# A linear-attention and expert kernel: the shift behind the sk scans, the last routing steps reordered, the first rows in quarters and the set-up moved

## The chip, the cores and the metric

The kernel runs on one core of a Trainium2 chip. That core has five engines with instruction streams of their own: TensorE (PE), VectorE (DVE), ScalarE (ACT), GpSimd (POOL) and SyncE (SP, which issues most of the DMAs). They meet at semaphores: an instruction can wait until a semaphore has reached a value, and raise one when it ends. The metric is the device time of one execution in microseconds (us); lower is better.

## The reference

4096 tokens (64 sequences of 64) of 256 channels go through two residual steps.

```python
x = x + _wkv(w, u, _layernorm(x), ctx)      # per channel, over the 64 tokens of a sequence
x = x + ffn(_layernorm(x))                  # the best of 8 experts per token

# _wkv without its guards against overflow, for token t of a sequence, k = layernorm(x), v = ctx:
#   y[t] = (p + exp(u + k[t]) * v[t]) / (q + exp(u + k[t]))
#   p    = exp(w) * p + exp(k[t]) * v[t]
#   q    = exp(w) * q + exp(k[t])

def ffn(x):
    logits = x @ router_w.T                              # 8 experts
    top_vals, top_idx = top_k(logits, 2)
    weight, expert = softmax(top_vals)[:, 0], top_idx[:, 0]
    act = silu(x @ gate_w[expert].T) * (x @ up_w[expert].T)   # 176 wide
    return weight * (act @ down_w[expert].T)
```

`p` and `q` are two scans along the tokens: in the kernel `sv` is the scan of exp(k) * v and `sk` the scan of exp(k).

## The kernel before

All of it is one hand-scheduled program. Each engine has its own instruction list, written as functions that a `step` of that engine calls in a fixed order; nothing reorders them. So an instruction that waits holds up everything behind it on its engine.

**Blocks.** The first part runs over 8 blocks (`BLOCKS`) of 512 tokens, in a software pipeline of 12 steps (`STEPS`). Buffers come in pairs, and block t uses half t mod 2. In step s an engine does the head of block s, the scans of block s-1, the division of s-2, logits and row transposes of s-3 and the statistics of s-4 (`active(s, lag)` says whether there is such a block). The way of one block:

- SP loads its rows (`load_rows`, L317), its context columns (`load_ctx`) and later its own columns (`load_columns`); from step 2 on also one expert's weights a step, and it stores finished rows (`store`).
- DVE takes the mean and variance of its rows (`stats1`, L849: four bn_stats, one per 128 tokens, and four bn_aggr); ACT makes 1/sigma of it (`ln1`, `get_rstd1`); DVE makes `nmr` = -mean/sigma (`shift1`, L861, 4 numbers per partition).
- With `rstd1` and `nmr`, ACT normalises three quarters of the rows (`normalise`, L537) and POOL the last (`normalise_last`, L396). PE turns the rows into channels (`to_channels`, L684).
- ACT: `exp_k` (ek = exp k), `exp_ku` (eb = exp(u + k)). POOL: `weigh` (ev = ek * v). DVE: `scan` over ek gives sk, `scan` over ev gives sv (L868, two instructions each, one per 128 channels; the decay stands in PSUM).
- POOL adds eb and sk (`denominator`, L386); ACT inverts the sum by logarithm and exponential (`log_den`, `invert`). PE makes the numerator (`read_out`); DVE multiplies (`divide`, L877); POOL adds the residual (`residual`; of the last block DVE adds the second half, `add_last`).
- PE makes the router's logits (`logits`) and turns the columns back into rows (`rows`, in two halves), ACT moves these out of PSUM (`evacuate`), DVE copies the logits (`keep_logits`) and takes the rows' statistics (`stats2`, L907), ACT makes 1/sigma (`ln2`, `rstd2`), SP stores the rows to DRAM.

DVE's order in a step is stats1, keep_logits, stats2, shift1, the sk scans, divide, the sv scans (L939). ACT's order is start_y, exp_k twice, log_den, ln1, invert, get_rstd1, log_den, exp_ku, invert, exp_ku, normalise, and then evacuations and the second statistics' roots (L547). POOL's is denominator, weigh, normalise_last, residual (L406). PE's is read_out, logits, rows (first half), to_channels, rows (second half) (L694).

**Set-up.** On DVE, `setup_bonus` (needs the load of w and u, L816), `setup_decay` (fills the decay in PSUM from exp(w), L822) and `setup_router` (the centred router, two diagonal matrices of exp(u) for the numerator, and three small tables in bf16, L830). ACT issues the loads of the constants `kc`, of w, u and the router, and makes exp(w) and exp(u) in `exp_wu` behind the first block's normalise. `wait_apart` (L237) waits for the constants too, before the first aggregates.

**Routing.** With all logits there, DVE marks each token's expert (`first_best`, L927, five short instructions over a range of 128-token tiles, each waiting for the one before through `link`), PE counts them (`rank_ps`, `tot_ps`, L714), and a string of short DVE instructions makes each token's slot (L981 to L996: `upto`, `base`, `slot`, `hi_b`, `lo_b`). Slots become lists of token ids by one-hot compares (`at_hi`, `num_hi`, `at_lo`; POOL and ACT make a part of `at_lo`) and a matmul. `first_best` runs over the first 24 tiles in step 9 and over the last 8 at the end; the last block's `stats2` stands between it and L981.

**Experts.** 39 tiles of 128 tokens of one expert each: POOL gathers rows by id (L436), the engines do the expert's three matmuls, POOL scatters the result (L442). This part is not touched.

The lines that decide the order at the end of DVE's block part and of the first block:

```python
            add_last(final)
            keep_logits(late)
            stats2(late)
            keep_logits(final)
            ...
            first_best(NT - 2 * JT, NT)
            stats2(final)
            dve.wait_ge(rank_ready, 1)
            dve.wait_ge(hot_ready, 2)
```

The functions that the diff touches:

## Time and profile before

| | us |
|---|---|
| median of 3 runs | 236.34 (236.08 to 238.09) |
| the profiled execution | 236.46 |
| its span, first to last instruction | 234.4 |

How to read the profile: PE is the matrix engine's matmuls, PEld its weight loads; a name with a q (SPq, ACTq) is an engine's DMA issue. A row of the timeline has the start, the time that the merged instructions took together, engine, line of the kernel, operation, `output<-inputs` by the program's names (buffer numbers left out; `shared` is the tile that holds rows, columns, context and ek), shapes, `xN` for N merged instructions, and in brackets the idle time of that engine just before and what ended it. `issue` there is time in which nothing that the profile shows was waited for. Busy shares over the whole span say little here, as the three parts of the kernel have different limits; rows are read part by part. PEclk is the granted share of TensorE's clock, 1.00 for 2.4 GHz and 0.50 for 1.2 GHz.

### The profile page before, as it was taken

How to read it: one execution, taken by the hardware profiler on the slowest of the kernel's cores; microseconds unless marked ns; L12 is line 12 of the kernel's file. 1: busy time of each engine (PE TensorE's matmuls, PEld its weight loads, DVE VectorE, ACT ScalarE, POOL GpSimd, SP SyncE). 2: the span in 40 equal slices, each digit the busy share in tenths (PEclk: the TensorE clock that was granted, in tenths of full speed). 3: DMA queues.
4: the chain of work that ended last, by engine and by line, in shares of the span. 5: the costliest groups of instructions: out<-in, count | busy, mean ns of one | idle time of the engine just before them, and what ended most of it. 6: DMA issues, size and time to landing. Idle time of an engine off the chain costs nothing.

```text
span 234.4 us, 3706 instructions
## 1 busy us (share of the span) xinstructions
PE 176.5 (75%) x824; PEld 124.3 (53%) x825; DVE 171.0 (73%) x511; ACT 104.1 (44%) x271; POOL 146.1 (62%) x144
## 2 busy tenths in 40 slices
PE   0224888697969789840308999999999999999930
PEld 0212346566665565730205777777777776776720
DVE  0589889999999999779943676766677665865630
ACT  2563877958769676233502333333323333232200
POOL 1085397695959695204446377777777777777550
PEclk9999999977967997755555999999999999999985
DMA  6469185776977356214013133333323233333200
GB/s 199 142 235 325 37 299 173 254 230 238 281 250 253 117 183 184 93 44 145 3 36 103 47 97 109 93 100 94 107 91 112 73 114 91 112 79 99 70 11 0
DMA packets 20679, 31.19 MB, mean 133 GB/s; under 512 B 2510, under 2 KB 14294, under 8 KB 20664
## 3 DMA queue, kind: packets, MB, share of 16 engines
q1 hardware_dynamic: 16472, 21.27, 27.3%
q0 software_dynamic: 3744, 9.51, 13.8%
q10 hardware_dynamic: 448, 0.23, 0.5%
q8 instruction: 6, 0.10, 0.2%
q14 instruction: 9, 0.07, 0.1%
HBM read 22.45 MB, written 9.47 MB: 136 GB/s over the span
## 4 chain that ended last, share of the span: by engine, by line
DVE 33%; PE 23%; issue 16%; POOL 12%; DMA 6%; ACT 5%; POOLq 1%; DVEq 1%; ACTq 0%
PE bank L765 11%; POOL shared L436 7%; DVE sv L874 6%; PE bank L785 6%; DVE six L854 5%; DMA shared<-x_rows,get_id 4%; DVE sk L874 4%; POOL out L442 4%; DVE yt L884 3%; DVE six L913 3%; PE bank L741 2%; DMA shared<-x 2%; DVE at_lo L1006 2%; ACT eb L508 2%; DVE nmr L865 2%
## 5 line engine op out<-in xcount | busy, mean ns | idle before, releaser
L765 PE MATMUL bank<-wgu,ngt 128*128 x156 | 54.3, 471 | 0.1
L442 POOL DMA_INDIRECT out<-ob,put_id x39 | 39.7, 1018 | 18.2 <-issue 11.7
L436 POOL DMA_INDIRECT shared<-x_rows,get_id x39 | 38.1, 977 | 17.9 <-issue 9.8
L785 PE MATMUL bank<-wdn,hht 88*128 x156 | 40.1, 380 | 0.0
L613 ACT ACTIVATE ngt<-bank 128x256 f32<-128x256 f32 x39 | 15.0, 384 | 41.5 <-PE bank L741 41.5
L1032 DVE TENSOR_SCALAR ng<-shared 128x256 f32 (+1 forms) x39 | 19.0, 488 | 19.7 <-DMA shared<-x_rows,get_id 19.1
L765 PEld LDWEIGHTS bank<-wgu,ngt 128*128 128x128 f32 x156 | 27.1, 193 | 9.6 <-issue 1.5
L691 PE MATMUL bank<-kc,shared 128*128 128x128 f32 x64 | 13.1, 371 | 22.2 <-ACT shared L543 22.2
L383 POOL TENSOR_TENSOR x2t<-yt,shared 128x512 f32<-128x512 f32 x15 | 18.8, 1272 | 16.0 <-DVE yt L884 16.0
L785 PEld LDWEIGHTS bank<-wdn,hht 88*128 88x128 f32 x156 | 26.5, 190 | 2.4 <-issue 0.2
L620 ACT ACTIVATE sg<-bank 128x176 f32<-128x176 f32 x39 | 12.4, 317 | 34.3 <-PE bank L765 34.3
L1043 DVE TENSOR_TENSOR hh<-bank,sg 128x176 f32<-128x176 f32 x39 | 13.1, 335 | 16.6 <-ACT sg L620 16.5
L691 PEld LDWEIGHTS bank<-kc,shared 128*128 128x128 f32 x64 | 10.4, 192 | 24.2 <-ACT shared L543 14.6
L371 POOL TENSOR_TENSOR ev<-shared 128x512 f32<-128x512 f32 x16 | 20.1, 1278 | 3.3 <-ACT shared L489 3.3
L679 PE MATMUL bank<-ev,diag 128*128 128x512 f32 x32 | 20.3, 718 | 2.1 <-DVE sv L874 1.1
L741 PE MATMUL bank<-kc,ng 128*128 128x128 f32 x78 | 15.8, 286 | 6.0 <-DVE ng L1032 6.0
L393 POOL TENSOR_TENSOR eb<-eb,sk 128x504 f32<-128x504 f32 x16 | 19.8, 1264 | 0.5 <-DVE sk L874 0.5
L1061 DVE SCALAR_TENSOR_TENSOR ob<-bank,wt,shared 128x256 f32<-128x256 f32 x39 | 18.4, 472 | 1.1 <-PE bank L785 0.9
L654 PEld LDWEIGHTS bank<-rwt,x2t 128*128 128x128 f32 x128 | 16.7, 205 | 3.8 <-issue 3.2
L874 DVE TENSOR_TENSOR_SCAN sk<-bank,shared 128x512 f32<-128x512 f32 x16 | 18.6, 1200 | 0.0
L874 DVE TENSOR_TENSOR_SCAN sv<-bank,ev 128x512 f32<-128x512 f32 x16 | 18.6, 1198 | 0.0
L680 PE MATMUL bank<-sv,kc 128*128 128x504 f32 x32 | 17.9, 644 | 0.0
(102 smaller groups left out, 298.0 us busy)
## 6 DMA issues: line engine op xcount, KB each, us to landing
x_rows<-row SPq DMA_DIRECT2D x8, 532.0 KB, 3.8
shared<-x SPq DMA_DIRECT2D x8, 512.0 KB, 4.0
shared<-ctx_t SPq DMA_DIRECT2D x8, 512.0 KB, 6.0
shared<-x_t SPq DMA_DIRECT2D x8, 512.0 KB, 4.0
wgu<-gate_up_t SPq DMA_DIRECT2D x8, 352.0 KB, 6.0
wdn<-down_t SPq DMA_DIRECT2D x8, 176.0 KB
shared<-x_rows,get_id POOLq DMA_INDIRECT x39, 2.8
out<-ob,put_id POOLq DMA_INDIRECT x39, 2.5
```

The costliest lines, as they stand in the source:

```text
L371: nc.gpsimd.tensor_tensor(ev[h][:, g, :], ek[h][:, g, :], vt[h][:, g, :], ALU.mult).then_inc(ev_ready[h], 1)
L383: nc.gpsimd.tensor_tensor(x2t[h][:, g, :], yt[h][:, g, :], xt[h][:, g, :], ALU.add).then_inc(x2t_ready[h], 1)
L393: nc.gpsimd.tensor_tensor(now, now, by_seq(sk[h][:, g, :])[:, :, 0:T - 1], ALU.add)\
L436: pool.indirect_dma_start(out=xg[:, n, :], out_offset=None, in_=scratch, in_offset=bass.IndirectOffsetOnAxis(ap=get_id[:, n:n + 1], axis=0 ...
L442: pool.indirect_dma_start(out=out, out_offset=bass.IndirectOffsetOnAxis(ap=put_id[:, n:n + 1], axis=0), in_=ob[n % 4][:, :], in_offset=Non ...
L679: nc.tensor.matmul(num_ps[g][:, :], diag[:, g, :], ev[h][:, g, :], start=True, stop=False)
L691: last = nc.tensor.transpose(kt_ps[g][:, j * P:(j + 1) * P], xn[h][:, j, g * P:(g + 1) * P], ident)
L741: last = nc.tensor.transpose(ngt_ps[k % 2][:, g * P:(g + 1) * P], ng[k][:, g * P:(g + 1) * P], ident)
L765: last = nc.tensor.matmul(gu_ps[k % 2][:, 0:2 * I], ngt[k][:, g, :], wgu_flat[:, g, bass.ds(at, 2 * I)], start=(g == 0), stop=(g == G - 1))
L785: last = nc.tensor.matmul(o_ps[k % 2][:, 0:C], hht[k][:, a, :], wdn_flat[:, a, bass.ds(at, C)], start=(a == 0), stop=(a == 1))
L874: vec.tensor_tensor_scan(state[h][:, g, :], decay_ps[g][:, :], data[h][:, g, :], 0.0, ALU.mult, ALU.add).then_inc(done[h], 1)
L1032: vec.tensor_scalar(ng[k][:, :], xt_[:, 0:C], xt_[:, MEAN:MEAN + 1], xt_[:, RSTD:RSTD + 1], ALU.subtract, ALU.mult).then_inc(ng_ready[k], 1)
```

## The change

Nothing of the arithmetic changes. What is moved or split:

- The first block's rows come in four loads of 128 tokens each (`load_first_rows`), each with its own semaphore `x0_in[j]`; DVE's first statistics wait for one quarter at a time. The waits on `x_in` of the even blocks count one load less.
- On ACT's queue w and u are loaded ahead of the constants; ACT runs `exp_wu` ahead of everything else.
- On DVE `setup_bonus` comes first, the three table copies (`setup_tables`) between the first statistics and the first shift, and `setup_router` right behind `setup_decay`, instead of between steps 1 and 2.
- In steps 3 to 7 `shift1` stands behind the sk scans instead of ahead of them.
- `first_best` is no longer split 24 + 8 tiles with the first part in step 9 ahead of the last division; it is split 28 + 4, with the 28 behind `add_last` and `keep_logits` of block 6, and the 4 behind the last `keep_logits`.
- The last block's `stats2` is cut in two: its first half stands where it was, its second half and the aggregates stand behind the instruction that makes `lo_b`.

```diff
+            def load_first_rows():
+                for j in range(JT):
+                    sp.dma_start(xr[0][:, j, :], x_v[:, 0, j]).then_inc(x0_in[j], 16)
...
-            load_rows((0, 0))
+            load_first_rows()
             run_blocks(step, 0, STEPS)
...
-                wait(pool, x_in[h], 16 * (i + 1))
+                wait(pool, x_in[h], 16 * (i + h))
...
-            act.dma_start(kc[:, :], consts).then_inc(const_in, 16)
             act.dma_start(wu[:, 0, :], w).then_inc(wu_in, 16)
             act.dma_start(wu[:, 1, :], u).then_inc(wu_in, 16)
+            act.dma_start(kc[:, :], consts).then_inc(const_in, 16)
...
+            exp_wu()
             act.wait_ge(const_in, 16)
             ln1((0, 0))
             get_rstd1((0, 0))
             normalise((0, 0))
-            exp_wu()
...
+            def setup_tables():
+                dve.wait_ge(const_in, 16)
+                vec.tensor_copy(order_b[:, :], kc[:, K_ORDER:K_ORDER + P])
+                vec.tensor_copy(iota_b[:, :], kc[:, K_IOTA:K_IOTA + P])
+                vec.tensor_copy(tile_b[:, :], kc[:, K_TILE:K_TILE + NT])
...
             def stats1(t):
                 i, h = t
-                wait(dve, x_in[h], 16 * (i + 1))
+                wait(dve, x_in[h], 16 * (i + h))
                 wait(dve, xn_ready[h], 2 * i)
                 for j in range(JT):
+                    if t == (0, 0):
+                        wait(dve, x0_in[j], 16)
                     last = vec.bn_stats(six1[h][:, j, :], xr[h][:, j, :])
...
+            def stats2_half(t, q):
+                i, h = t
+                wait(dve, rows_read[h], 2 * i + q + 1)
+                for j in (2 * q, 2 * q + 1):
                     last = vec.bn_stats(six2[h][:, j, :], row[h][:, j, 0:C])
                 last.then_inc(six2_ready[h], 1)
+            def stats2_join(t):
+                i, h = t
+                wait_apart(dve, six2_ready[h], 2 * i + 2)
                 for j in range(JT):
                     last = vec.bn_aggr(row[h][:, j, MEAN:RSTD + 1], six2[h][:, j, :])
                 last.then_inc(mv2_ready[h], 1)
...
-                if active(s, 0):
+                if active(s, 0) and s < 3:
                     shift1(t)
-                if s == BLOCKS + 1:
-                    for h in range(2):
-                        dve.wait_ge(logit_read[h], BLOCKS // 2 - 1)
-                    first_best(0, NT - 2 * JT)
                 if active(s, 1):
                     scan(back(t, 1, 2), sk, ek, ek_ready, sk_ready)
+                if active(s, 0) and s >= 3:
+                    shift1(t)
...
+            setup_bonus()
             stats1((0, 0))
+            setup_tables()
             shift1((0, 0))
-            setup_bonus()
             setup_decay()
+            setup_router()
             dve.wait_ge(decay_ready, 1)
-            run_blocks(step, 1, 2)
-            setup_router()
-            run_blocks(step, 2, 3)
+            run_blocks(step, 1, 3)
             keep_router()
...
             keep_logits(late)
+            dve.wait_ge(logit_read[0], BLOCKS // 2)
+            dve.wait_ge(logit_read[1], BLOCKS // 2 - 1)
+            first_best(0, NT - JT)
             stats2(late)
             keep_logits(final)
-            dve.wait_ge(logit_read[0], BLOCKS // 2)
             dve.wait_ge(logit_read[1], BLOCKS // 2)
-            first_best(NT - 2 * JT, NT)
-            stats2(final)
+            first_best(NT - JT, NT)
+            stats2_half(final, 0)
...
                                      op0=ALU.mult, op1=ALU.add).then_inc(lo_ready, 1)
+            stats2_half(final, 1)
+            stats2_join(final)
```

ACT's `normalise` has the same changed wait as POOL's `normalise_last`. The blocks' `stats2` is the two halves and the join one behind the other. The table copies leave `setup_router`.

## Rows read from the trace of the kernel before

**Rows 1.** Busy time by engine, granted clock and DMA in one block's stretch.
```profile
core 0: us, PE busy (x) PEld busy (x) DVE busy (x) ACT busy (x) POOL busy (x), PEclk, DMA share, GB/s
...
49.90:60.30 10.40, 8.66 (x41) 6.23 (x40) 10.19 (x29) 7.92 (x19) 7.94 (x8) 0.84 0.83 257
```

**Rows 2.** DMA issues: KB and us to landing, then one issue on the timeline.
```profile
kc<-consts ACTq DMA_DIRECT2D x1, 215.5 KB, 3.9
...
wu<-u ACTq DMA_DIRECT2D x1, 1.0 KB, 6.2
...
1.76 0.52 ACTq L460 DMA_DIRECT2D wu<-u  x1
```

**Rows 3.** Timeline of the first three blocks, 0 to 24 us.
```profile
5.43 1.41 DVE L854 BATCH_NORM_STATS2 six<-shared 128x6 f32<-128x256 f32 x4 [5.43 <-DMA shared<-x]
...
7.99 0.16 DVE L865 SCALAR_TENSOR_TENSOR nmr<-mv,rstd 128x4 f32<-128x4 f32 x1 [0.67 <-ACT rstd L535]
...
10.16 0.67 DVE L826 COPY bank<-exp_w 128x504 f32<-128x504 f32 x1 [1.73 <-issue]
...
11.84 2.49 POOL L371 TENSOR_TENSOR ev<-shared 128x512 f32<-128x512 f32 x2 [2.94 <-ACT shared L489]
...
13.96 0.40 DVE L865 SCALAR_TENSOR_TENSOR nmr<-mv,rstd 128x4 f32<-128x4 f32 x1 [0.60 <-ACT rstd L535]
...
18.75 0.38 DVE L833 TENSOR_REDUCE rsum<-rw 8x1 f32<-8x256 f32 x1
19.06 2.00 DVE L835 TENSOR_SCALAR diag<-kc,exp_u 128x128 f32<-128x128 f32 x2
...
21.66 1.39 DVE L854 BATCH_NORM_STATS2 six<-shared 128x6 f32<-128x256 f32 x4
...
23.57 0.30 ACT L528 ACTIVATE lnv<-mv,kc 128x4 f32<-128x4 f32 x1 [3.76 <-DVE mv L858]
```

**Rows 4.** Timeline of step 5, 49 to 60 us, and one row of step 7.
```profile
49.93 1.37 DVE L854 BATCH_NORM_STATS2 six<-shared 128x6 f32<-128x256 f32 x4
...
52.23 2.51 POOL L371 TENSOR_TENSOR ev<-shared 128x512 f32<-128x512 f32 x2
...
53.86 0.90 DVE L865 SCALAR_TENSOR_TENSOR nmr<-mv,rstd 128x4 f32<-128x4 f32 x1
...
54.69 2.33 DVE L874 TENSOR_TENSOR_SCAN sk<-bank,shared 128x512 f32<-128x512 f32 x2
...
55.08 1.57 ACT L543 ACTIVATE shared<-shared,nmr,rstd 128x256 f32<-128x256 f32 x3
...
56.70 1.97 PE L691 MATMUL bank<-kc,shared 128*128 128x128 f32 x8 [1.74 <-ACT shared L543]
...
59.62 0.60 ACT L469 ACTIVATE row<-bank 128x512 f32<-128x512 f32 x1 [2.20 <-PE bank L669]
...
77.53 1.09 PE L691 MATMUL bank<-kc,shared 128*128 128x128 f32 x8 [0.21 <-ACT shared L543]
```

**Rows 5.** Timeline of step 8, ACT's first logarithm.
```profile
82.33 0.71 ACT L502 ACTIVATE eb<-eb,shrink 128x504 f32<-128x504 f32 x1 [1.48 <-POOL eb L393]
```

**Rows 6.** Timeline from the early first-best to the one-hot compares, 91 to 113 us.
```profile
91.12 0.32 DVE L931 TENSOR_REDUCE best<-logit 128x24 f32<-128x192 f32 x1
...
92.64 1.00 DVE L936 TENSOR_TENSOR hot<-kc,first 128x192 bf16<-128x192 f32 x1
...
99.96 0.19 DVE L902 COPY logit<-bank 128x32 f32<-128x32 f32 x1 [1.63 <-PE bank L654]
...
102.67 0.42 PE L715 MATMUL bank<-hot,one_b 128*128 128x256 bf16 x1
...
103.39 0.75 DVE L913 BATCH_NORM_STATS2 six<-row 128x6 f32<-128x256 f32 x2 [0.93 <-ACT row L469]
...
104.55 0.65 DVE L981 TENSOR_TENSOR_SCAN upto<-same_e,bank 128x256 f32<-128x256 f32 x1
...
108.58 1.45 DVE L999 TENSOR_TENSOR at_hi<-iota_b,hi_b 128x1248 bf16<-128x1248 bf16 x1
...
110.07 2.61 DVE L1002 TENSOR_TENSOR num_hi<-at_hi,tile_b 128x1248 bf16<-128x1248 bf16 x1
```

More of the change, by code:

```diff
@@ L214, in build @@
         x_in, xt_in, v_in, rows_out = (sems(n, 2) for n in ("x_in", "xt_in", "v_in", "rows_out"))
+        x0_in = sems("x0_in", JT)
         six1_ready, mv1_ready, lnv1_ready, rstd1_ready, nmr1_ready, xn_ready = (sems(n, 2) for n in (
@@ L538, in normalise @@
                 i, h = t
-                wait(act, x_in[h], 16 * (i + 1))
+                wait(act, x_in[h], 16 * (i + h))
                 wait(act, nmr1_ready[h], i + 1)
@@ L838, in setup_router @@
                 vec.tensor_scalar_mul(rmean[:, :], rsum[:, :], 1.0 / C).then_inc(setup_v, 1)
-                vec.tensor_copy(order_b[:, :], kc[:, K_ORDER:K_ORDER + P])
-                vec.tensor_copy(iota_b[:, :], kc[:, K_IOTA:K_IOTA + P])
-                vec.tensor_copy(tile_b[:, :], kc[:, K_TILE:K_TILE + NT])
                 dve.wait_ge(setup_v, 4)
@@ L905, in keep_logits @@
                 last.then_inc(logit_read[h], 1)
-            def stats2(t):
+            def stats2_half(t, q):
                 i, h = t
-                for j in range(JT):
-                    if j % 2 == 0:
-                        wait(dve, rows_read[h], 2 * i + j // 2 + 1)
+                wait(dve, rows_read[h], 2 * i + q + 1)
+                for j in (2 * q, 2 * q + 1):
                     last = vec.bn_stats(six2[h][:, j, :], row[h][:, j, 0:C])
                 last.then_inc(six2_ready[h], 1)
-                wait_apart(dve, six2_ready[h], i + 1)
+            def stats2_join(t):
+                i, h = t
+                wait_apart(dve, six2_ready[h], 2 * i + 2)
                 for j in range(JT):
@@ L918, in stats2 @@
                 last.then_inc(mv2_ready[h], 1)
+            def stats2(t):
+                stats2_half(t, 0)
+                stats2_half(t, 1)
+                stats2_join(t)
             done = [0]
```

## The prediction

> **What bounds the kernel now.** I read the page's slices first, then the chain of waits, then the timeline of three places that the diff touches. The reader should see three regimes. In the first 30 us single waits decide: the vector engine (DVE) stands still for one number, then spends 2.9 us on set-up while the scalar engine (ACT) stands idle for it. From block 3 on every block takes 10.4 us and DVE is busy for 10.19 of it [rows 1]; it is the bound, but only just, as ACT and TensorE (PE) form a ring of nearly that length. Behind the last block the work is one long string of short DVE instructions, up to the first gathered row. The expert tiles behind that are not touched, so a gain ahead of them shifts them as they are.
>
> One thing is needed throughout. The shift, a 4-element DVE instruction, takes 0.16 us at 7.99 [rows 3], yet 0.90 us at 53.86, and ends at 54.76, when POOL's pair of products (52.23 + 2.51 = 54.74) ends [rows 4]. The one at 13.96 ends at 14.36, and POOL's pair at 14.33 [rows 3]. So a DVE instruction that reads two SBUF tiles stands until POOL's running instruction is over. The set-up's two diagonal products, 2.00 us for what is nothing but 128x128 each, meet POOL in the same way [rows 3]; the scans and the products out of PSUM do not.
>
> **Part 1, the start.** The small loads of w and u move ahead of the constants, and the bonus (which needs u) ahead of the first statistics. Before, u was issued at 1.76 and landed 6.2 us later, the constants took 3.9 [rows 2]; the statistics began at 5.43 and the first shift at 7.99 [rows 3]. Now u is no longer behind the constants, but DVE waits for it before anything else, and the constants, needed before the aggregates, start one us later. An issue takes 0.52, so u goes out at about 1.2 and the constants at 1.76. Bounds: all as quick as the constants were, u at 5.1 and the constants at 5.7, so with 0.4 for the bonus the statistics begin at 5.5 and the shift comes at about 8.0; or u in 3 us, which lets the quarters begin at 4.6 and the shift come 0.7 sooner (u as slow as before is rival 2). I take -0.3. The three table copies fall into the 0.7 us in which DVE waits for ACT's rstd; without that cover they cost some 0.4. The three more issues on SP delay the second rows and the first context by some 1.5 us; both are needed after 10.
>
> The Trainium skill (SBUF — State Buffer, "Summary: rules for kernel authors") speaks against quarters: for a transfer, one DMA and not several. No row here shows transfers of one queue waiting for each other's landing; if they did, the case is the second half of rival 2.
>
> **Part 2, the set-up.** DVE idles 1.73 us before the decay copies, waiting for exp(w) behind ACT's normalise [rows 3]. With the exponentials done first, the decay follows the shift at once. The router set-up goes into the gap. It took 21.66 - 18.75 = 2.91, of which the diagonals 2.00 [rows 3]. Free of POOL it is between 0.9 and 2.9; as the blocked shift came down to 0.16, I take 0.15 for each diagonal, 1.2 in all (2.9 would make this part -2.5). So block 1's statistics come 0.3 + 1.73 - 1.2 = 0.8 us earlier, and its shift is issued at about 13.1 instead of 13.96. But there POOL is running its first products (from 11.84 before, so from 11.5 now, two of 1.25): at 12.8 one ends and the next begins. Caught by the second, the shift ends at 14.1, and the scans gain 0.25; slipping through at the first end it gains 1.3. I take the first. Then block 2's statistics start where the set-up started, 18.75 - 0.25 = 18.5, not 21.66: **-3.1 us**. ACT, which idled 3.76 us for these statistics until 23.57 and so was free at 19.8, is free at 19.0 now and does not hold them up; read-out and ek of the next block are ready before DVE asks for them.
>
> **Part 3, the shift behind the sk scan (blocks 3 to 7).** Taking it away lets the scan begin at 53.86 instead of 54.69 [rows 4], and put behind the scan, where POOL has finished and itself waits for it, it costs 0.1: DVE's block falls from 10.4 to 9.7. What queues behind it: normalise on ACT and its last quarter on POOL. Normalise started 5.15 us after the block's statistics (49.93, 55.08); now it cannot before 3.93 + 2.33 + 0.16 = 6.4. That is 1.25 later, once, and not in each block, for ACT's work is not stretched. But the ring behind it is: normalise, PE's transposes (1.97 us at 56.70), ACT's evacuation at 59.62 after 2.20 us of idling for PE, then exponentials, logs, inverses and normalise again. ACT is busy for 7.92 of 10.40 [rows 1] and idles 2.20 of the remaining 2.48 on PE, so the ring needs 10.1 as long as PE runs at its lower clock there. At its higher one the eight transposes take 1.09 (77.53, after 0.21 us of idling rather than 1.74 [rows 4]), 0.9 less, and with the four behind them the ring is some 1.2 shorter: 8.9.
>
> So: block 3's normalise, set by ACT, keeps -3.1. DVE gains some 0.8 in that block, and at block 4 normalise stands 1.2 later behind statistics that are 3.9 earlier: -2.7. From there three blocks at 10.1 instead of 10.4 give 0.9 more: -3.6 at block 7. There ACT waited 1.48 us for POOL (82.33 [rows 5]) and so was free at 80.85. POOL and DVE, whose blocks take 9.7, are then early; ACT is ready at 80.85 - 3.6, plus 1.2 for PE's transposes of block 7 if they are at the lower clock, as 56.70's: 78.45, 3.9 before 82.33. I let all behind it follow at its old distance: **-3.9 us** at the end of the blocks, of which 3.1 are part 2's.
>
> Bounds of the shift: nothing per block (the ring stays at 10.4) leaves -3.1; a ring at the higher clock throughout lets DVE set the pace, 0.4 more in each of three blocks and no 1.2, -6.3.
>
> **Part 4, the end.** The early first-best (91.12 to 93.64, 2.5 us [rows 6]) leaves its place ahead of the last division and comes behind the last addition and logits of block 6, for 28 tiles (2.8). Ahead of the last logits DVE idles 1.63 us (99.96); the last division, no longer behind 2.5 us of first-best, comes sooner, and so do addition and logits of block 6: the rest of the cover. Without that rest it would cost up to 1.2. I put it at nothing, and the four-tile remainder, some 0.3 shorter, too: PE's last transposes stand before the rank matmul.
>
> The scan of the totals waited for the second half of the last statistics (0.93 us idle at 103.39), though the ranks were there at 102.67 + 0.42 = 103.1 [rows 6]. Now it starts then, not at 104.55: -1.45. The half itself (0.75, and 0.4 from there to the scan for the aggregates) goes behind lo_b, 1.2 us, while POOL makes its first compares. Those and DVE's shut each other out: num_hi takes 2.61 where at_hi takes 1.45 for as many elements [rows 6]. With POOL running its first compare under the statistics, which it doesn't block, DVE loses only what was to be lost later: I price the insertion at 0.2 (bounds 0 and 1.2). **-1.25 us.** The last rows are stored some 4 us later than lo_b then, and land before the table of ids is made.
>
> **Sum.** -3.9 - 1.25 = -5.15, against the profiled execution's 236.46 (span 234.4 and 2.06 around it): 231.3. That execution lies 0.12 over the median shown, 236.34, from which -5.15 gives 231.2.
>
> **Rivals.**
> 1. *The blocks give nothing more, and the end half.* A later normalise keeps PE idle, its transposes at the lower clock, and POOL's products slip under the shift. For it: the ring is within 0.3 us of DVE's old pace. Against: ACT's busy time is not raised. Part 2's 3.1 and half of part 4: 236.3 - 3.1 - 0.6 = 232.6.
> 2. *The start comes late.* u lands 6.2 us after its issue at 1.2, at 7.4, and DVE, which now waits for it first, begins the statistics at 7.8 instead of 5.43: the first shift comes 2.3 late instead of 0.3 early, 231.2 + 2.6 = 233.8. It decides from a first shift at 10 on. For it: a load of 1 KB that took 6.2 us. Against: the constants that stood before it took 3.9 in the same crowd. Or the quarters wait for each other's landing, each with half of the constants' 3.9: the last lands some 8 us after the first's issue, 3 late, and the time is 231.2 + 3.3 = 234.5 (0.03 of this rival's chance). The skill's one-DMA rule bears on this half; by the fixed 2.0 us of DMA: Bandwidth & Descriptors ("Anatomy of one DMA") it is 8 us too, an estimate.
> 3. *Slower.* Place: PE's clock in the blocks. Each block's PE work fits 10.4 because part of it runs at the higher clock (granted mean 0.84 [rows 1]); the transposes show the price, 1.97 for 1.09. PE is busy 8.66 there at that mean, so 8.66 x 0.84 / 0.6 = 12.1 at a mean of 0.6, two more than the ring's 10.1, and five such blocks cost 10: 241. It decides when PE's work reaches 11.2 a block, at a mean of about 0.65. Against: PE has the same work in shorter blocks.
> 4. *The gain is larger*: the first shift of block 1 slips through (1.1) or PE stays high (up to 2.5): 228.5.
>
> **How the numbers follow.** Forecast 0.52 (own range 229.8 to 232.4), rival 1 0.16, rival 2 0.13, rival 3 0.06, rival 4 0.13. 228.2 to 233.9 leaves out a little under 2 in 10: rival 3, half of 2, the ends of 1 and 4. Within 1% of 236.34 is 234.0 to 238.7, about what a measurement of this kernel can't tell from no change. Forecast, 4 and most of 1 lie below, and half of 2: faster 0.84, the same 0.11, slower 0.05.
>
> **What would show it.** Right: no wait of 3.76 on ACT before block 2; statistics of block 2 near 18.5; shifts of 0.16 behind the scan; blocks of 9.7 to 10.1; the scan of the totals right behind the ranks. Wrong: a first shift after 8.5; shifts still ending with POOL's products; ACT idle before normalise in each block while blocks stay at 10.4; PE at the lower clock through whole blocks; DVE still in first-best when the last logits are there.

## The result and the profile after

The kernel after takes 227.67 us (median of 4 runs, 227.01 to 227.91), the kernel before on the same chip 236.59: a ratio of 0.961 with the interval 0.956 to 0.966, so 9 us faster where 5 were forecast, and below the range. The profiled execution took 227.52 us with a span of 225.1 (before 234.4). Runs of one kernel lie in two groups some 1.7 us apart (the kernel before at 236.1 to 236.9 and at 237.4 to 238.7), so a few tenths are read from the traces, not from medians.

The gain by marks of the two timelines, in us from the span's start; the last column is what the forecast's steps gave for the same mark:

| mark | before | after | moved | forecast |
|---|---|---|---|---|
| first shift | 7.99 | 6.83 | -1.16 | -0.3 |
| first sk scan of block 1 | 14.28 | 11.86 | -2.42 | -0.25 |
| statistics of block 2 | 21.66 | 16.34 | -5.32 | -3.1 |
| normalise of block 7 | 75.91 | 69.33 | -6.58 | -3.6 |
| first logarithm of step 8 | 82.33 | 75.05 | -7.28 | -3.9 |
| sv scan of block 7 | 86.71 | 79.01 | -7.70 | -3.9 |
| scan of the totals | 104.55 | 94.21 | -10.34 | -5.35 |
| first gathered row used | 122.64 | 112.50 | -10.14 | -5.15 |
| end of the span | 234.4 | 225.1 | -9.3 | -5.15 |

The timeline of the first blocks of the kernel after (start, us, engine, line, operation; in brackets the idle time before and what ended it), against [rows 3]:

```profile
3.63 0.17 DVE L823 TENSOR_SCALAR bonus<-wu 128x2 f32<-128x2 f32 x1 [3.63 <-DMA wu<-u]
...
6.83 0.16 DVE L875 SCALAR_TENSOR_TENSOR nmr<-mv,rstd 128x4 f32<-128x4 f32 x1 [0.33 <-ACT rstd L540]
...
8.43 0.46 DVE L846 TENSOR_SCALAR diag<-kc,exp_u 128x128 f32<-128x128 f32 x2
...
10.63 2.48 POOL L376 TENSOR_TENSOR ev<-shared 128x512 f32<-128x512 f32 x2 [2.97 <-ACT shared L494]
...
11.78 0.16 DVE L875 SCALAR_TENSOR_TENSOR nmr<-mv,rstd 128x4 f32<-128x4 f32 x1 [0.66 <-ACT rstd L540]
...
16.34 1.38 DVE L864 BATCH_NORM_STATS2 six<-shared 128x6 f32<-128x256 f32 x4
...
18.24 0.30 ACT L533 ACTIVATE lnv<-mv,kc 128x4 f32<-128x4 f32 x1 [0.60 <-DVE mv L868]
```

u is there at 3.63, the diagonals cost 0.46 instead of 2.00, ACT idles 0.60 ahead of block 2 instead of 3.76, and block 1's shift is 0.16 long. One block in the middle and its stretch in the busy times, against [rows 4] and [rows 1]:

```profile
42.82 1.38 DVE L864 BATCH_NORM_STATS2 six<-shared 128x6 f32<-128x256 f32 x4
...
45.43 2.51 POOL L376 TENSOR_TENSOR ev<-shared 128x512 f32<-128x512 f32 x2 [0.26 <-ACT shared L494]
...
46.76 2.30 DVE L884 TENSOR_TENSOR_SCAN sk<-bank,shared 128x512 f32<-128x512 f32 x2
...
48.98 0.14 DVE L875 SCALAR_TENSOR_TENSOR nmr<-mv,rstd 128x4 f32<-128x4 f32 x1
...
49.47 1.58 ACT L548 ACTIVATE shared<-shared,nmr,rstd 128x256 f32<-128x256 f32 x3
...
51.11 1.97 PE L696 MATMUL bank<-kc,shared 128*128 128x128 f32 x8 [1.39 <-ACT shared L548]
```
```profile
core 0: us, PE busy (x) PEld busy (x) DVE busy (x) ACT busy (x) POOL busy (x), PEclk, DMA share, GB/s
42.80:52.45 9.65, 8.26 (x41) 6.12 (x40) 9.44 (x29) 7.77 (x18) 8.00 (x8) 0.85 0.88 276
```

The scan starts while POOL's products (to 47.94) still run, the shift behind it takes 0.14, and the statistics of blocks 4 to 7 stand 9.64 us apart (33.18, 42.82, 52.46, 62.09) instead of 10.4. DVE is busy for 9.44 of 9.65. The end of the routing, against [rows 6]:

```profile
88.61 1.13 DVE L953 TENSOR_TENSOR hot<-kc,first 128x224 bf16<-128x224 f32 x1
...
91.11 0.16 DVE L912 COPY logit<-bank 128x32 f32<-128x32 f32 x1
...
94.21 0.69 DVE L998 TENSOR_TENSOR_SCAN upto<-same_e,bank 128x256 f32<-128x256 f32 x1 [0.85 <-PE bank L720]
...
98.29 0.74 DVE L922 BATCH_NORM_STATS2 six<-row 128x6 f32<-128x256 f32 x2
...
99.43 1.80 DVE L1018 TENSOR_TENSOR at_hi<-iota_b,hi_b 128x1248 bf16<-128x1248 bf16 x1
...
101.27 2.40 DVE L1021 TENSOR_TENSOR num_hi<-at_hi,tile_b 128x1248 bf16<-128x1248 bf16 x1
```

The scan of the totals now waits for PE's ranks (L720) and nothing else, and DVE is no longer idle ahead of the last logits at 91.11, where it stood for 1.63.

### The profile page after: what moved, and what is told of

Read it like the earlier page. It is cut to its first block, busy times and chain, and to the rows that moved or that the text cites. A ratio compares the mean times of both kernels' runs of the same rounds, so it can differ in the third digit from the quotient of the medians.

```text
span 225.1 us, 3706 instructions
## 1 busy us (share of the span) xinstructions
PE 174.8 (78%) x824; PEld 124.8 (55%) x825; DVE 165.1 (73%) x511; ACT 103.1 (46%) x271; POOL 145.3 (65%) x144
## 4 chain that ended last, share of the span: by engine, by line
DVE 30%; PE 25%; issue 16%; POOL 15%; DMA 6%; ACT 4%; POOLq 1%; SPq 1%; DVEq 0%; ACTq 0%
POOL shared L441 10%; PE bank L770 8%; DVE sv L884 6%; POOL out L447 5%; DVE sk L884 5%; DMA shared<-x_rows,get_id 5%; DVE six L864 4%; PE bank L790 3%; PE bank L659 3%; DVE six L922 3%; PE bank L674 2%; DVE yt L894 2%; PE bank L684 2%; PE bank L746 2%; PE bank L696 2%
## 5 line engine op out<-in xcount | busy, mean ns | idle before, releaser
L770 PE MATMUL bank<-wgu,ngt 128*128 x156 | 54.9, 476 | 0.1
L1051 DVE TENSOR_SCALAR ng<-shared 128x256 f32 (+1 forms) x39 | 18.9, 484 | 20.5 <-DMA shared<-x_rows,get_id 20.2
L770 PEld LDWEIGHTS bank<-wgu,ngt 128*128 128x128 f32 x156 | 27.6, 196 | 9.9 <-issue 1.9
L1062 DVE TENSOR_TENSOR hh<-bank,sg 128x176 f32<-128x176 f32 x39 | 13.1, 335 | 16.6 <-ACT sg L625 16.4
L684 PE MATMUL bank<-ev,diag 128*128 128x512 f32 x32 | 19.4, 692 | 1.0 <-DVE rwt L855 1.0
L474 ACT ACTIVATE row<-bank 128x512 f32<-128x512 f32 x16 | 9.5, 595 | 17.8 <-PE bank L674 17.8
```

The lines of the kernel that those rows point to most:

```text
L684: nc.tensor.matmul(num_ps[g][:, :], diag[:, g, :], ev[h][:, g, :], start=True, stop=False)
L770: last = nc.tensor.matmul(gu_ps[k % 2][:, 0:2 * I], ngt[k][:, g, :], wgu_flat[:, g, bass.ds(at, 2 * I)], start=(g == 0), stop=(g == G - 1))
L1051: vec.tensor_scalar(ng[k][:, :], xt_[:, 0:C], xt_[:, MEAN:MEAN + 1], xt_[:, RSTD:RSTD + 1], ALU.subtract, ALU.mult).then_inc(ng_ready[k], 1)
```

## The experiments

**Each part undone in the kernel after.** Shift ahead of the sk scan again:

```diff
-                if active(s, 0) and s < 3:
+                if active(s, 0):
                     shift1(t)
...
-                if active(s, 0) and s >= 3:
-                    shift1(t)
```


> The changed kernel with the shift ahead of the sk scans in every block again, all else as changed. Theory (POOL's products hold the shift up, and DVE pays it once a block): shifts of 0.9 us that end with POOL's products, blocks of 10.3 to 10.4 us instead of 9.7, and 1.5 to 2.4 us lost: 229.2 to 230.1. Rival (the ring of ACT and TensorE is the bound and the later normalise costs what the scan gains): the same time as changed within 0.5, 227.2 to 228.2.

230.75 us, ratio 0.973 (0.968 to 0.978), span 228.8. The timeline of its block 5:

```profile
47.59 2.51 POOL L376 TENSOR_TENSOR ev<-shared 128x512 f32<-128x512 f32 x2
49.23 0.89 DVE L875 SCALAR_TENSOR_TENSOR nmr<-mv,rstd 128x4 f32<-128x4 f32 x1
50.04 2.32 DVE L884 TENSOR_TENSOR_SCAN sk<-bank,shared 128x512 f32<-128x512 f32 x2
```

The shift ends at 50.12 with POOL's pair at 50.10, blocks are 10.4 again. The shift's place is worth about 3 us (0.973 against 0.961), above the 1.5 to 2.4 expected: 0.76 in each of four blocks; in the profiled execution another 0.7 is a first shift that came at 7.52. The old order of the end (first-best split 24 and 8, the last statistics whole):

```diff
-            first_best(0, NT - JT)
...
-            stats2_half(final, 0)
+            stats2(final)
...
-            stats2_half(final, 1)
-            stats2_join(final)
```


> The changed kernel with the routing steps at the end in their old order (first-best 24 + 8 tiles, the last statistics whole ahead of the scan of the totals). Theory: the scan of the totals starts some 1.4 us later behind the last logits and the last division waits for first-best; 1.3 to 2.5 us lost, 229.0 to 230.2. Rival (the gain of this end came from TensorE's clock alone, which is the earlier blocks' doing): at most 0.6 lost, up to 228.3.

228.84 us, ratio 0.965 (0.959 to 0.970), span 226.9. From the sv scan of block 7 to the scan of the totals it takes 16.82 instead of 15.20 us, from lo_b to the ids 10.00 instead of 10.22: -1.6 and +0.2 for the new order. Part of the 1.6 is TensorE's clock: in three runs below that have the new end and whose last products met the low clock as here (the pause, and the two with the clock held) it takes 15.54 to 15.62, so the order is worth 1.2 to 1.3. The router's set-up between steps 1 and 2 again:

```diff
-            setup_router()
             dve.wait_ge(decay_ready, 1)
-            run_blocks(step, 1, 3)
+            run_blocks(step, 1, 2)
+            setup_router()
+            run_blocks(step, 2, 3)
```


> The changed kernel with the router set-up between steps 1 and 2 again (table copies stay ahead). Theory: block 2's statistics start 2.7 to 2.9 us later than the 16.34 of the changed kernel, since POOL's products hold up the diagonals there again, and block 1's shift is issued 1.1 earlier but ends with or before POOL's first product; 2.0 to 2.9 lost, 229.7 to 230.6. Rival (the time is filled by another wait): under 1 lost, up to 228.7.

230.17 us, ratio 0.972 (0.965 to 0.979): the diagonals take 2.24 at 17.38, beside POOL's products from 17.05, and the statistics of block 2 start at 19.98. The old start (constants ahead of the weights, rows whole, bonus and exponentials late):

> The changed kernel with the first rows in one load, the constants ahead of w and u, and bonus and exponentials behind the first shift, as before; router set-up, shift and end as changed. Theory (the start gave 1.2 us, and 1.1 more since block 1's shift comes before POOL's first product ends): first shift near 8.0, exponentials late again, block 1's shift ends with POOL's second product; 2.0 to 4.0 lost, 229.7 to 231.7. Rival (only the start's own 1.2): 228.5 to 229.2.

231.67 us, ratio 0.977 (0.971 to 0.983). The first shift is at 7.92, but block 2's statistics at 21.31, 4.97 late: not the shift, as I expected, but the set-up, kept early, runs into POOL's first products (diagonals 1.54 at 11.53, POOL from 11.71), and block 1's statistics start at 14.29. That the parts lean on each other is seen at block 2's statistics: the old start costs 4.97 there and the old place of the set-up 3.64, together more than the 5.32 by which they moved.

**Two parts alone in the kernel before.** The set-up moved, and the start with rows whole:

```diff
             setup_decay()
+            setup_router()
             dve.wait_ge(decay_ready, 1)
-            run_blocks(step, 1, 2)
-            setup_router()
-            run_blocks(step, 2, 3)
+            run_blocks(step, 1, 3)
```


> The kernel before with the router's set-up on VectorE moved alone, from between steps 1 and 2 to ahead of step 1; loads, shift and end as before. Theory (the set-up pays only where the first blocks start early enough that its two diagonals fall clear of GpSimd's first products): the diagonals still take about 2 us together, block 1's statistics start near 14.3 instead of 11.5 us, block 2's at 20.5 to 21.4 instead of 21.66, and the time falls by 0.2 to 1.2 us, ratio 0.995 to 0.999. Rival (the set-up's place is worth 2.5 to 3 us by itself, as taking it out of the kernel after suggests): block 2's statistics at 18.5 to 19.2 and ratio 0.987 to 0.990.

```diff
-            act.dma_start(kc[:, :], consts).then_inc(const_in, 16)
             act.dma_start(wu[:, 0, :], w).then_inc(wu_in, 16)
             act.dma_start(wu[:, 1, :], u).then_inc(wu_in, 16)
+            act.dma_start(kc[:, :], consts).then_inc(const_in, 16)
...
+            exp_wu()
             act.wait_ge(const_in, 16)
...
+            setup_bonus()
             stats1((0, 0))
             shift1((0, 0))
-            setup_bonus()
```


> The kernel before with the start alone changed: the weights' load ahead of the constants' on ScalarE's queue, the exponentials of the weights first and the bonus first on VectorE; the rows whole, the shift, the set-up and the end as before. Theory (block 1's shift passes ahead of GpSimd's second product or not by ScalarE's distance from block 0): first shift at 6.8 to 7.6 instead of 7.99 us, block 1's shift 0.16 us long instead of 0.40, block 2's statistics at 20.2 to 20.9 instead of 21.66, later blocks still 10.4, time 0.5 to 1.7 us lower, ratio 0.993 to 0.998. Rival (the start is worth the 3.7 us that taking it out of the kernel after cost): block 2's statistics at 18 and ratio 0.985.

The set-up alone: 0.998 (0.995 to 1.001), block 2's statistics at 21.94 (20.5 to 21.4 expected), diagonals 1.54. The start alone: 1.001 (0.998 to 1.004), and here theory and rival both missed: the first shift came not at 7 but at 9.66, for the constants were late. Alone neither part gains anything that can be measured; together with the quarters they gain 5 us by block 2.

**What the quarters do.** The kernel after with the first rows in one load:

```diff
-                for j in range(JT):
-                    sp.dma_start(xr[0][:, j, :], x_v[:, 0, j]).then_inc(x0_in[j], 16)
+                sp.dma_start(xr[0][:, :, :], x_v[:, 0]).then_inc(x0_in[0], 16)
```


> The kernel after with the first rows of x in one load again and the first reduction waiting for that one. Theory (quarters are worth about nothing, the weights and bonus ahead of the constants are what starts the blocks early): first shift at 6.8 to 7.6 us as in the kernel after (6.83), blocks unchanged at 9.6, 227.0 to 228.3 us, ratio to the kernel before 0.957 to 0.966. Rival (the quarters bring the first rows in earlier): first reduction 0.5 us later or more, all later marks shifted by it, 228.5 us or more.

229.64 us, ratio 0.965 (0.960 to 0.970), first shift 9.66: the rival's sign, and five times its half microsecond. DMA issues of the first 30 us (KB, us to landing), first of the kernel after, then with rows whole:

```profile
kc<-consts ACTq DMA_DIRECT2D x1, 215.5 KB, 3.2
wu<-w ACTq DMA_DIRECT2D x1, 1.0 KB, 2.3
wu<-u ACTq DMA_DIRECT2D x1, 1.0 KB, 2.4
```
```profile
kc<-consts ACTq DMA_DIRECT2D x1, 215.5 KB, 6.8
wu<-w ACTq DMA_DIRECT2D x1, 1.0 KB, 3.3
wu<-u ACTq DMA_DIRECT2D x1, 1.0 KB, 5.2
```

Either the quarters gain by landing one by one, or their four issues (0.73 to 2.54) hold SP's next bulk loads back: the second rows go out at 2.59, with rows whole at 1.21. The same kernel with rows whole and a pause on SP's queue:

```diff
                 sp.dma_start(xr[0][:, :, :], x_v[:, 0]).then_inc(x0_in[0], 16)
+                sp.wait_ge(wu_in, 32)
```


> The kernel after with the first rows of x in one load, and SyncE's queue waiting for the weights' arrival before it issues the second tile's rows and all later loads. Theory (the quarters pay because their four issues hold the later bulk loads back, so that the constants and weights land early): the first aggregation waits for the constants until 5.5 to 6.5 us instead of 8.62, first shift at 6.7 to 7.6 instead of 9.66, time 227.0 to 228.5 us, ratio 0.957 to 0.963. Rival (the quarters pay because they land one by one): first shift stays at 8.5 us or later, time 229 us or more, ratio 0.965 or more.

226.22 us, ratio 0.955 (0.950 to 0.960), a little below what was expected and not apart from the kernel after; constants in 3.5 us, u in 3.7, first shift at 7.72 (0.1 outside what was expected). So it is mostly the room that counts: holding the bulk loads of 512 KB back, and nothing else, brings the small loads of the other queue in earlier and wins 1.94 of the 2.83 us. The rest is small and uncertain: in nine profiled executions with quarters the first shift came anywhere from 6.83 (the kernel after, the earliest) to 7.56, as the last quarters landed. The order of the small loads, with quarters:

> The kernel after with the constants' load ahead of the weights' again, all else as in after: quarters, bonus first on VectorE, exponentials first on ScalarE. Theory (weights that follow the constants land late, and the bonus ahead of the statistics makes the blocks wait for them): bonus at 5.0 to 6.0 us instead of 3.63, first shift at 8.0 to 9.0 instead of 6.83, block 2's statistics at 17.5 to 18.5 instead of 16.34, time 228.6 to 229.8 us, ratio 0.965 to 0.971. Rival (with quarters the queues are clear enough that the order of the small loads does not matter): first shift at 6.8 to 7.3 and ratio 0.957 to 0.962.

The first shift came at 8.57 and block 2's statistics at 18.07, as expected, 1.73 late; but 227.80 us and a ratio of 0.962 (0.956 to 0.967) are those of the kernel after. A start 1.7 us later cost nothing that can be measured. Where it came back is shown below.

**What blocks the shift.** Four one-element instructions with one SBUF tile and scalars in place of the one that reads two tiles, in the kernel before, then in the kernel after with the shift ahead of the scan:

```diff
-                vec.scalar_tensor_tensor(out=nmr1[h][:, :], in0=mv1[h][:, :, 0], scalar=-1.0, in1=rstd1[h][:, :],
-                                         op0=ALU.mult, op1=ALU.mult).then_inc(nmr1_ready[h], 1)
+                for j in range(JT):
+                    last = vec.tensor_scalar(nmr1[h][:, j:j + 1], mv1[h][:, j, 0:1], rstd1[h][:, j:j + 1], -1.0,
+                                             ALU.mult, ALU.mult)
+                last.then_inc(nmr1_ready[h], 1)
```


> The kernel before, with the shift made by four one-element instructions that read one SBUF tile and a per-partition scalar, in place of one that reads two SBUF tiles. Theory (it is the second SBUF input that has to wait for POOL): the four together take 0.3 to 0.6 us and end before POOL's products do, a block falls from 10.4 to about 10.1, where the ring of ACT and TensorE holds it; 1 to 2.5 us gained. Rival (the place in DVE's order is slow, whatever reads there, or these wait for POOL too): the last of the four still ends with POOL's products, blocks stay at 10.4, no gain.

> The changed kernel with the shift ahead of the sk scans again, but made by four one-element instructions with one SBUF tile each. Theory: no wait for POOL, so most of the 2.7 us that the shift's old place cost in the run before come back: blocks of 9.8 to 10.1, 1.0 to 2.2 us faster than that run (ratio to before 0.963 to 0.968). Rival (they wait as the one did): as that run, ratio 0.97 to 0.975.

Ratios 1.003 (1.000 to 1.007) and 0.974 (0.968 to 0.980, beside 0.973 with the one instruction). The timeline of block 5 of the first:

```profile
52.90 2.51 POOL L371 TENSOR_TENSOR ev<-shared 128x512 f32<-128x512 f32 x2
54.54 0.55 DVE L866 TENSOR_SCALAR nmr<-mv,rstd 128x1 f32<-128x1 f32 x4
55.00 2.33 DVE L876 TENSOR_TENSOR_SCAN sk<-bank,shared 128x512 f32<-128x512 f32 x2
```

They are over at 55.09, while POOL runs to 55.41: not blocked, in blocks of 10.05. The Trainium skill (SBUF — State Buffer, "Who interferes with whom") says that a DVE instruction with two SBUF inputs contends with a GpSimd one that reads SBUF, and that one with at most one such input doesn't, outside its 2-port perf modes. For the shift this trace agrees: 0.89 with two, 0.55 for four with one. But the number of inputs is not all of it: the diagonals read one SBUF tile and a scalar, and took 2.24 beside POOL's products where they take 0.46 clear of them, and a cast with one input took 1.23 (13.27, the set-up moved alone) where it takes 0.20. Whether these ran in such a mode no profile shows.

No time was gained, against both expectations. Four instructions cost 0.4 more than one, which the early blocks pay too: in the second run the statistics of blocks 4 to 7 stand 10.05 to 10.4 apart instead of 10.4, but block 2's statistics come at 17.88 instead of 17.03. In the first run the first gathered row came 1.25 us earlier, and the end did not (see below). Behind the scan the one instruction costs 0.14.

**The clock of TensorE.** Six transposes of the identity, results unused, ahead of each block's own from block 2 on, and 36 and 20 of them behind the counting and the id matmuls:

> The changed kernel with six transposes of the identity, whose result is not used, ahead of each block's transposes from block 2 on, where TensorE idles. Theory (the ring of ACT and TensorE is long because TensorE's transposes run at the lower clock): granted clock 1.00 through the blocks, the eight transposes 1.1 us instead of 1.97, blocks at DVE's 9.6 and 1.0 to 2.0 us gained against the changed kernel (ratio 0.953 to 0.957). Rival (DVE alone sets the pace, and the added work gets in the way): within 0.5 us of the changed kernel or slower.

> The changed kernel with 36 transposes of the identity behind the counting matmuls and 20 behind the matmul that makes the ids, results not used, so that TensorE does not idle until the first expert tile. Theory (the expert part took 0.8 us longer in the changed kernel because the clock rose only 6.7 us behind its first tile, against 5.2 before): clock high from its start or soon after, the expert part 1.5 to 3.7 us shorter than the 112.6 us of the changed kernel, ratio 0.945 to 0.954. Rival (that part is paced by gathers and scatters): no shorter.

The first gave 229.22 (226.90 to 231.22), 0.968 (0.960 to 0.976), with no gain: its blocks stayed at 9.64 with the granted clock at 1.00 from 40 to 60 us as with 0.66 from 60 to 70, so DVE alone sets the pace there. The second gave 0.956 (0.949 to 0.963), not apart from the kernel after; the clock was high when the first gathered row came, fell 1.75 us behind it, and the experts' part took 111.8 us, 0.8 less where 1.5 to 3.7 were expected. Then with the work spread over the routing's waits, and with no gap left before the first tile:

```diff
+            warm(20)
+            pe.wait_ge(lo_ready, 1)
+            warm(10)
+            pe.wait_ge(at_hi_ready, 1)
+            warm(12)
             pe.wait_ge(num_hi_ready, 2)
+            warm(4)
...
             last.then_inc(id_ready, 1)
+            warm(46)
...
             transpose_x((0, 0))
+            warm(5)
             transpose_x((0, 1))
+            warm(3)
```
(30 and 2 in place of 46 and 3 in the first of the two.)

> The kernel after with matrix transposes of the identity into an unused bank added on TensorE, results unused, between the routing's own products and behind the first transposes of the rows, so that TensorE works through the routing. Theory (the expert part is as long as the low clock reaches into it: 111.7 us where the clock rose 5.2 us behind the first tile's transposed rows, 112.6 at 6.7): the clock is at the higher level when the first tile's rows come, the expert part takes 109.5 to 111.0 us, the time is 1.5 to 3 us under that of the kernel after, ratio to the kernel before 0.948 to 0.955. Rival (the first tiles wait for their rows and weights, not for the clock): the clock is high but the expert part stays at 111.7 to 112.6 us, ratio 0.957 to 0.963.

> As the kernel with the work held through the routing, with 46 instead of 30 of the added transposes behind the id matmul, so that TensorE has no gap while the first gather is under way, and 3 instead of 2 behind the second transposes. There the clock fell at 113.9 us and rose again at 117.2, and the first tile's four gate and up matmuls took 2.71 us. Theory (the expert part is as long as the low clock reaches into it): clock high through the first tile, these four at 1.35 us, the expert part at 110.0 to 111.3 us, time 222.5 to 224.0 us, ratio 0.936 to 0.944. Rival (it falls behind the same waits all the same, or the first tiles wait for weights): expert part 111.7 to 112.2 us, ratio 0.944 to 0.948.

224.24 us, 0.944 (0.940 to 0.949), and 224.85, 0.948 (0.944 to 0.953): both faster than the kernel after, not apart from each other. In the first the clock fell again at the first tile and the experts' part took 111.9 us, where 109.5 to 111.0 were expected. Its first gathered row came 0.8 us earlier (111.70), but the scan of the totals, ahead of all the added work, was 0.54 earlier already (93.67); from lo_b to the ids it took 9.87 instead of 10.22. The second holds the clock; first the windows of the kernel after, then its own (PE busy, granted clock, DMA share, GB/s):

```profile
112.00:116.00 4.00, 2.38 (x6) 0.50 0.36 102
116.00:120.00 4.00, 4.00 (x12) 0.60 0.35 102
120.00:124.00 4.00, 4.00 (x22) 1.00 0.11 34
```
```profile
112.00:116.00 4.00, 3.37 (x19) 1.00 0.43 113
116.00:120.00 4.00, 4.00 (x22) 1.00 0.43 120
120.00:124.00 4.00, 4.00 (x21) 1.00 0.10 34
```

The first tile's four gate and up matmuls, again of the kernel after and of this one:

```profile
114.97 2.71 PE L770 MATMUL bank<-wgu,ngt 128*128 x4
```
```profile
114.34 1.45 PE L781 MATMUL bank<-wgu,ngt 128*128 x4
```

From the first gathered row (111.79) to the end (222.4) it takes 110.6 us, as the theory said; its time missed the 222.5 to 224.0 that went with it. The same work in the kernel before, and the pause and the full gap together:

> The kernel before with the matrix transposes of the identity added on TensorE through the routing and behind the first tile's transposes, results unused, and nothing of the change. Theory (the clock that the routing and the first tile meet is a cost of its own, apart from the change): clock at the higher level in the routing, id to first gather as before, expert part 111.0 to 112.0 us, time 0.3 to 2 us lower, ratio 0.991 to 0.999. Rival (the gain of the added work in the kernel after depends on what the change moved): ratio 0.999 or more.

> The kernel after with the first rows whole and the later bulk loads held until the weights are in, and with the transposes of the identity added on TensorE through the routing and the gap before the first tile. Theory (in the kernel held through the gap the last block was already clear of the low clock, so the start adds only what it is earlier or later by): first shift at 7.7 us as in the kernel with the pause alone, where the held one had 7.47, expert part 110.6 us, span 222.2 to 223.2, time 224.0 to 225.5 us, ratio 0.943 to 0.951. Rival (the two gains, 0.6 and 1.2 hundredths of the time, add up): 222.0 to 223.6 us, ratio 0.935 to 0.943.

In the kernel before: 234.72 us, 0.989 (0.984 to 0.993), a little more gained than expected, and 110.5 us behind the first gathered row (123.65 to 234.2) where it had 111.7; the profiled execution ends at 234.2 all the same, as it was 1.1 us late at the scan of the totals, ahead of the added work. So that cost was there before the change. Together: 225.08 us, 0.947 (0.943 to 0.951), first shift 7.74, experts 110.4; they don't add up beyond 0.948, as the theory had it, only the span was 0.2 above its bound (223.4).

## Why the prediction was right or wrong

**Right.** The direction, the mechanisms of the set-up, of the shift behind the scan and of the scan of the totals, and two terms of the end: the scan of the totals -1.45 forecast, 1.49 less from the last logits to it (4.59 to 3.10); the half inserted behind lo_b 0.2 forecast, 0.22 measured. The set-up freed of POOL took 1.15 (8.11 to 9.26) where 1.2 stood, and the way from block 1's scan to block 2's statistics is 4.48 after, 4.47 to the set-up before, as the step assumed. The shift behind the scan made blocks of 9.64 (9.7 forecast).

**Wrong, the start: -0.3 forecast, -1.16 measured.** I let the constants and u share out the old landing times and set the quarters at nothing but a delay for other loads. That delay is most of the gain: with rows whole the same order of small loads has its first shift at 9.66, with a pause in place of the quarters at 7.72. The half of rival 2 in which u lands late was right for a start without quarters (u 5.2 us behind its issue, against 2.4 with them). Part of the -1.16 is luck: with the same start the other eight profiled executions have -0.43 to -0.84. The rule of the Trainium skill (SBUF — State Buffer, "Summary: rules for kernel authors") that I cited against quarters, one DMA and not several, is not refuted: one DMA with a pause took no longer in all.

**Wrong, block 1's shift: caught forecast, it slipped through, and with the exponentials gone came sooner (1.3 more).** I set it against POOL's products (shift issued at 13.1, first product over at 12.8) as if the two moved apart. They don't: ACT releases both, the products with its read-out of block 0 and the shift with rstd, so the shift comes 4.95 us behind the first one in the kernel after, with rows whole (9.66, 14.61), with the pause (7.72, 12.67) and with the constants first (8.57, 13.52), and is 0.16 long each time, at the change from POOL's first product to its second (10.63 and two of 1.24 in the kernel after). Before, the exponentials of the weights stood in between and made it 5.97. That is rival 4's first half. The two together are 0.86 + 1.3 of the 2.2 by which block 2's statistics came earlier than forecast.

**Wrong in size, the blocks.** I let a ring of ACT and PE hold normalise at 10.1 and gave blocks 3 to 7 and the step behind them 0.8 in all; they gave 1.96 at the logarithm. Normalise came every 9.9 us in the low stretches (49.47 to 69.33), but it had slack: DVE's statistics kept to 9.64 whatever the clock. And I let sv of the last block follow the logarithm at its old distance; it came 0.4 closer, as 4.38 became 3.96.

**Wrong, the moved first-best, put at nothing; and not foreseen, the clock outside the blocks.** From sv of block 7 to the last logits it took 13.25 before and 12.10 after, 1.15 of the gain. The products of the last block met the low clock before and the high one after, before, then after:

```profile
87.98 2.07 PE L679 MATMUL bank<-ev,diag 128*128 128x512 f32 x2
```
```profile
81.01 1.02 PE L684 MATMUL bank<-ev,diag 128*128 128x512 f32 x2
```

But before, that cost nothing at the next step: first-best stood ahead of the last division, which began 6.56 us behind sv in each of the six runs with the old end, and block 6's logits were copied 9.35 behind sv, whatever the products took. With first-best behind it, the division waits for the products. Its last part before, after, and in the run with the pause, where the products met the low clock again:

```profile
93.27 1.47 DVE L884 TENSOR_TENSOR yt<-bank,eb 128x504 f32<-128x504 f32 x2
```
```profile
84.97 0.68 DVE L894 TENSOR_TENSOR yt<-bank,eb 128x504 f32<-128x504 f32 x1 [0.64 <-ACT eb L513]
```
```profile
85.23 0.68 DVE L894 TENSOR_TENSOR yt<-bank,eb 128x504 f32<-128x504 f32 x1 [1.30 <-PE bank L685]
```

Block 6's logits now come 7.38 us behind sv, and from there DVE, which has the 28 tiles of first-best in that place, takes 4.72 to the last logits without a wait, where it took 3.89 with 1.63 of waiting: 1.98 sooner, less 0.83. In six runs with the new end in which the low clock lay on the products (the pause is one of them) the copy comes at 8.43 to 8.75 and the last logits at 13.15 to 13.47, about where they were before. So the moved first-best gave nothing at the low clock and 1.15 together with the high one, and where the low clock fell is luck as far as these runs show. What the high clock would give with the old end no run shows.

A second place is step 8, where DVE has no first statistics to do. In the kernel after the clock was low there (0.50 from 72 to 74), on the row transposes that the second statistics wait for; with the constants first it was at 1.00 from 68 to 88. The second statistics of step 8 of the two:

```profile
74.11 0.75 DVE L922 BATCH_NORM_STATS2 six<-row 128x6 f32<-128x256 f32 x2 [1.18 <-ACT row L474]
```
```profile
74.02 1.38 DVE L922 BATCH_NORM_STATS2 six<-row 128x6 f32<-128x256 f32 x4
```

One has 1.18 us of waiting in it, the other none: that is most of how a start 1.73 us later ended 0.5 later at sv of block 7 (79.49). From block 7's first statistics to the last logits the kernels with the new end took from 27.65 us (constants first) to 30.16 (rows whole), 29.02 in the kernel after. A microsecond or two at the start can be hidden or doubled by this, which is why the start is read at block 2 and not from the time. And the experts, which I put at no change, got 0.85 longer (111.7 to 112.6): the clock rose 6.7 us behind the first gathered row instead of 5.2. Over the runs that part is 111.7 at 5.1 (old start), 112.8 at 7.5 (old end), 113.4 at 8.0 (four scalars in the kernel before), and 110.4 to 110.6 where it was high from the first row on: some 0.6 us for each us between 5 and 8. It is why the four scalars brought the first gathered row 1.25 us earlier and nothing at the end.

In sum: 0.86 at the start, 1.3 at block 1, 1.2 in the blocks, 0.4 at sv, 1.15 behind it and 0.1 at the end, less 0.85 for the experts, are 4.16; 9.3 - 5.15 is 4.15. Rival 3 had the clock as a price in the blocks, up to 10 us; there the granted mean stayed at 0.83 to 0.86, and DVE's pace hid it. What makes the clock fall where it does was not tried beyond filling PE's waits.

## What to carry to other kernels

Cost a load's place by what runs beside it on all queues: splitting, pausing and reordering are one term. The same reordered small loads gave a first shift at 9.66, 7.72 or 6.83, by when the bulk loads of the other queue were issued. Two instructions that one engine releases keep their distance when both move, so whether they collide is read from what that engine does between them, not from when they came before. And a clock that falls and rises matters only where no other engine covers the matmuls; look there first, in the string behind the loop and in the first tile. Filling the gaps ahead of that tile with work that nobody needs gave 1.1 to 1.7 % on top by the medians; in the traces 1.0 to 2.3 us of it lie behind lo_b, where the added work is.

## What the runs showed of the hardware

A load of 1 KB on one queue landed in 5.2 us with the other queue's second 512 KB load issued at 1.21 us, in 3.7 with that load held to 4.88, and in 2.4 where four loads of 128 KB stood in place of the first and the next 512 KB went out at 2.59. An instruction of 4 numbers per partition that reads two SBUF tiles took 0.16 us, or as long as POOL's products still ran (0.89 beside a pair that ended with it); four with one tile took 0.55 and passed, while a 128x128 cast with one tile took 1.23 beside such products and 0.20 clear of them. PE at work through its waits kept the clock at 1.00 from 100 us on in one run, where the kernel after has 0.50 up to 119; with shorter fillings it fell again, 2.0 us behind the first gathered row.
